# Feed-forward tiles of a routed transformer block issued between the last attention steps

## The edit

The first 24 feed-forward tiles are made full tiles that are known once 57 attention tiles are ranked: VectorE builds their row and expert tables ("early") between steps 60 and 62, and their rows are loaded from then on. Pieces of feed-forward tiles -3 to 5 are placed on each engine inside steps 64, 65 and 66 (`between`), and the tables of the other 48 tiles are built between tiles 6 and 12. The padding rows of the experts' regions are all written by the sync engine's queue, where GpSimd, the sync engine and ScalarE had shared them. The feed-forward output of TensorE goes to one PSUM bank (`o_ps`) instead of two in turn, and the transposed rows to `f_ps` instead of `m_ps`. The working copies of w2 get buffers of their own. The last attention tile leaves out the state update that nothing reads.

```diff
+EARLY = 24
+DRAIN_AT = TILES - UNROLL
+SEEN = DRAIN_AT - 3
...
-        w2_now = [wo_g[:, :, :].rearrange("p g e -> p (g e)")[:, k * CHUNKS * E:(k + 1) * CHUNKS * E] for k in range(4)]
+        w2_now = [sb(f"w2_now{k}", [P, CHUNKS * E])[:, :] for k in range(4)]
...
+        def drain(body, n, between=nothing):
+            body(n, n // UNROLL, n % UNROLL, lambda k: 0 <= n + k < TILES, between)
...
# sync engine
+            sp.wait_ge(s["early_steps"], EARLY_ROWS)
...
+            for k in range(4):
+                sp.wait_ge(scattered[k], 16 * ((SEEN - 1 - k) // 4 + 1))
+            for u in range(FUNROLL):
+                if u == 4:
+                    sp.wait_ge(s["o_ready"], TILES)
+                load_rows(first_row(u), u)
+            for j in range(FUNROLL, 2 * FUNROLL):
+                next_rows(j, j // FUNROLL, j % FUNROLL)
+            sp.wait_ge(s["table_steps"], PAD_I_KNOWN)
+            for e in range(EXPERTS):
+                at = sp.value_load(pad_i[0:1, e:e + 1], min_val=0, max_val=EXPERTS * REGION - P)
+                sp.dma_start(dispatch[bass.ds(at, P), :], pad_rows[:, :]).then_inc(s["pads_out"], 16)
...
# GpSimd
+            drain(step, TILES, lambda at: early(0, 3))
+            drain(step, TILES + 1, lambda at: early(3, 4))
+            drain(step, TILES + 2, lambda at: early(4, 5))
+            early(5, EARLY)
...
# ScalarE
-            act.wait_ge(s["table_steps"], TABLES_DONE)
+            act.wait_ge(s["early_steps"], EARLY_DONE)
             act.wait_ge(s["ffn_weights_in"], 16 * N_FFN_LOADS)
-            ffn_steps(act, ffn)
+            ffn_at(ffn, -3, -2)
+            fill = {"onT": (0,), "std2": (1, 2), "h2T": (3,)}
+            drain(step, TILES, lambda at: ffn_at(ffn, *((-1,) if at == "o" else fill[at])))
+            drain(step, TILES + 1, lambda at: ffn_at(ffn, 4))
+            ffn_at(ffn, 5)
+            ffn_steps(act, ffn, 6)
...
# VectorE
+            dve.wait_ge(s["rank_steps"], 4 * SEEN)
...
+            drain(step, DRAIN_AT)
+            early(v.tensor_tensor(ee[:, :, :], *cumulative(), ALU.mult))
...
+            drain(step, DRAIN_AT + 1)
+            early(v.reduce_sum(exps_all[:, js], behind[:, few, :], AX.X))
...
+            drain(step, DRAIN_AT + 2)
+            drain(step, DRAIN_AT + 3)
...
-                    v.tensor_tensor(y1[:, slot_ % 2, :], y_ps(slot_ % 2), w1_now[slot_ % 4][:, COL_B2:WW], ALU.add).then_inc(s["y_steps"], 1)
+                    v.tensor_tensor(y1[:, slot_ % 2, :], o_ps[:, 0:E], w1_now[slot_ % 4][:, COL_B2:WW], ALU.add).then_inc(s["y_steps"], 1)
...
+            ffn_at(ffn, -2)
+            fill = {"norm": (-1, 0), "xn2": (1, 2, 3)}
+            drain(step, TILES, lambda at: ffn_at(ffn, *fill[at]))
+            drain(step, TILES + 1, lambda at: ffn_at(ffn, 4))
+            drain(step, TILES + 2, lambda at: ffn_at(ffn, 5))
...
+            ffn_at(ffn, 6)
+            table(v.tensor_copy(n_t[:, :], n_s[:, :]))
+            table(v.tensor_tensor(ee[:, :, :], *cumulative(), ALU.mult))
+            table(v.reduce_sum(t_end[:, :], ee[:, :, :], AX.X))
+            ffn_at(ffn, 7)
...
# TensorE
-                    wait(pe, s["y_steps"], 3 * (m - 2) + 1)
+                    wait(pe, s["y_steps"], 3 * (m - 1) + 1)
                     for q in range(CHUNKS):
-                        last = mm(y_ps(u % 2), hidT[u % 2][:, q, :], w2_now[u % 4][:, q * E:(q + 1) * E],
+                        last = mm(o_ps[:, 0:E], hidT[u % 2][:, q, :], w2_now[u % 4][:, q * E:(q + 1) * E],
...
-            pe.wait_ge(s["table_steps"], TABLES_DONE)
-            ffn_steps(pe, ffn)
+            pe.wait_ge(s["state_done"], 2 * (TILES - 1))
+            ffn_at(ffn, -3, -2)
+            fill = {"oT": (-1,), "onT": (0,), "proj": (1, 2), "h2T": (3,), "gate": ()}
+            drain(step, TILES, lambda at: ffn_at(ffn, *fill[at]))
+            fill_next = {"h2T": (4,), "gate": (5,)}
+            drain(step, TILES + 1, lambda at: ffn_at(ffn, *fill_next[at]))
+            drain(step, TILES + 2)
+            ffn_steps(pe, ffn, 6)
```

More of the change, by code:

```diff
@@ L86, in adaln_block @@
         eps_ln = sb("eps_ln", [P, 1])
+        tile_row = sb("tile_row", [P, FTILES])
         lim_hi = sb("lim_hi", [P, GROUPS + 1])
@@ L155, in adaln_block @@
         ee = sb("ee", [P, EXPERTS, EXPERTS])
-        behind, jumps = (spare[:, k * 1024:k * 1024 + FTILES * EXPERTS]
-                         .rearrange("p (j e) -> p j e", e=EXPERTS) for k in range(2))
+        behind, jumps = (sb(n, [P, FTILES - EARLY, EXPERTS]) for n in ("behind", "jumps"))
+        full_at, cut, cut_off, used_next = (sb(n, [P, EXPERTS]) for n in ("full_at", "cut", "cut_off", "used_next"))
+        row_off = sb("row_off", [P, 1])
         valid, exps_all, rows_f, rows_a, nowhere = (sb(n, [P, FTILES]) for n in ("valid", "exps_all", "rows_f", "rows_a", "nowhere"))
@@ L188, in adaln_block @@
             "h2T_ready", "h2T_done", "gate_ready", "gate_steps", "rank_ready", "rank_steps",
-            "scat0", "scat1", "scat2", "scat3", "pads_out", "pads_out_sp", "pads_out_act", "table_steps",
+            "scat0", "scat1", "scat2", "scat3", "pads_out", "early_steps", "table_steps",
             *(f"xt{k}" for k in range(FUNROLL)), "w1_set", "w2_set", "xtT_ready", "xtT_done", "hid_ready", "hid_lo_done",
@@ L204, in adaln_block, with nothing @@
         SPREAD = {-3: (0,), -2: (1, 2), -1: (3, 4, 5, 6, 7)}
-        PAD_I_KNOWN, PADS_KNOWN, ROWS_KNOWN, TABLES_DONE = 1, 2, 21, 25
-        PADS_BY_POOL, PADS_BY_SP = range(0, 2), range(2, 5)
-        PADS_BY_ACT = range(5, EXPERTS)
+        EARLY_ROWS, EARLY_DONE = 11, 21
+        PAD_I_KNOWN, ROWS_KNOWN, TABLES_DONE = 1, 16, 18
         x_t = x.rearrange("b (n p) e -> (b n) p e", p=P).rearrange("t p e -> (t p) e")
         out_rows = out.rearrange("b s e -> (b s) e")
+        def nothing(at):
+            pass
+        def drain(body, n, between=nothing):
+            body(n, n // UNROLL, n % UNROLL, lambda k: 0 <= n + k < TILES, between)
         def steps(engine, body, first, last, lo=1):
@@ L222, in steps, with ffn_at, ffn_steps @@
                 body(n, n // UNROLL, n % UNROLL, lambda k, n=n: 0 <= n + k < TILES)
-        def ffn_steps(engine, body, lo=1):
-            last = FTILES // FUNROLL - 1
-            for m in range(-3, lo * FUNROLL):
+        def ffn_at(body, *ms):
+            for m in ms:
                 body(m, m // FUNROLL, m % FUNROLL, lambda k, m=m: 0 <= m + k < FTILES)
+        def ffn_steps(engine, body, first):
+            lo, last = EARLY // FUNROLL, FTILES // FUNROLL - 1
+            ffn_at(body, *range(first, lo * FUNROLL))
             with engine.Fori(lo, last) as i:
@@ L231, in ffn_steps @@
                     body(i * FUNROLL + u, i, u, lambda k: True)
[L232 to L237, removed]
+            ffn_at(body, *range(last * FUNROLL, FTILES + 1))
         def spread_ps(b):
@@ L351, in load_rows, with next_rows @@
                 sp.dma_start(xt[u][:, :], dispatch[bass.ds(at, P), :]).then_inc(xt_loaded[u], 16)
-            begin = [first_row(u) for u in range(4)]
+            def next_rows(j, i, u):
+                sp.wait_ge(s["res_done"], (i - 1) * FUNROLL + u + 1)
+                settled(sp)
+                sp.wait_ge(s["res_i_done"], (i - 1) * FUNROLL + u + 1)
+                settled(sp)
+                load_rows(first_row(j), u)
+            for k in range(4):
[10 more added lines that the diff above has]
+                sp.dma_start(dispatch[bass.ds(at, P), :], pad_rows[:, :]).then_inc(s["pads_out"], 16)
+            for j in range(2 * FUNROLL, EARLY):
+                next_rows(j, j // FUNROLL, j % FUNROLL)
+            sp.wait_ge(s["table_steps"], ROWS_KNOWN)
             for k in range(4):
                 sp.wait_ge(scattered[k], 16 * GROUPS)
[L355 to L360, removed]
-                for u in range(FUNROLL):
[L362 to L366, removed]
+            sp.wait_ge(s["pads_out"], 16 * EXPERTS)
+            with sp.Fori(EARLY // FUNROLL, FTILES // FUNROLL) as i:
+                for u in range(FUNROLL):
+                    next_rows(i * FUNROLL + u, i, u)
         @block.gpsimd
@@ L402, in _, with step @@
             pool.wait_ge(s["dve_setup"], SETUP_DONE)
-            def step(n, gr, u, exists):
+            def step(n, gr, u, exists, between=nothing):
                 def grp(k):
@@ L441, in step @@
                                     ALU.add).then_inc(s["h_steps"], 1)
+                if exists(-3) and not exists(0):
+                    between("slot")
                 if exists(-3):
@@ L451, in step @@
                                          in_=stage[k][:, :], in_offset=None).then_inc(scattered[k], 16)
[L452 to L458, removed]
+            steps(pool, step, FIRST, TILES - 1, lo=2)
             def add(j, u, i):
@@ L472, in store, with early @@
                                      oob_is_err=False).then_inc(stored[u], 16)
[L473 to L477, removed]
+            def early(first, last):
```

(128 more changed lines are left out.)

1 line of the change is left out of this document (removed).

## The computation

```python
h = layernorm(x) * (1 + ca) + sa
q, k, v = split(h @ qkv_w + qkv_b)                 # 16 heads of 8
qf, kf = relu(q @ proj), relu(k @ proj)            # 64 features per head
x = x + ga * ((qf @ cumsum(kf * v)) / (qf . cumsum(kf) + 1e-6) @ out_w + out_b)
h = layernorm(x) * (1 + cb) + sb
e = argmax(h @ gate_w.T + gate_b + expert_bias)    # one expert per token
x = x + gb * (relu(h @ w1[e] + b1[e]) @ w2[e] + b2[e])
```

## Where the time went without the edit

| | before |
|---|---|
| time, median of 3 runs | 801.65 us (801.11 to 805.78) |
| profiled execution: time, span | 802.66 us, 800.9 us |
| TensorE (PE) busy | 724.0 us, 90% |
| VectorE (DVE) busy | 603.1 us, 75% |
| ScalarE (ACT) busy | 514.5 us, 64% |
| GpSimd (POOL) busy | 376.5 us, 47% |
| mean granted TensorE clock | 0.969 |

### Its profile

The page is one execution under the profiler, slowest core; times in us unless marked ns, Lnnn a source line. Parts: engine busy times, 40 slices in busy tenths (PEclk is TensorE's granted clock), DMA queues, the critical chain, the costliest instruction groups (busy, mean ns, idle before and its releaser), DMA issues.

```text
span 800.9 us, 34097 instructions
## 1 busy us (share of the span) xinstructions
PE 724.0 (90%) x10144; PEld 607.6 (76%) x10144; DVE 603.1 (75%) x2346; ACT 514.5 (64%) x1444; POOL 376.5 (47%) x681
## 2 busy tenths in 40 slices
PE   4989899999999999999999999999998459999993
PEld 1567677777777777777877777777886359999993
DVE  6747588877777777877777777877787658888883
ACT  2356576767767676676766776676774147777771
POOL 2113344544444444544445444544443317777785
PEclk9989999999999999999999999999999579999997
DMA  2256543333333343333433333333332155555440
GB/s 70 63 123 167 150 106 90 101 92 100 95 95 94 89 104 91 98 90 91 104 90 99 92 93 101 97 89 93 97 93 63 67 157 144 147 137 141 130 139 13
DMA packets 118838, 81.99 MB, mean 102 GB/s; under 512 B 15887, under 2 KB 113441, under 8 KB 118800
## 3 DMA queue, kind: packets, MB, share of 16 engines
q1 hardware_dynamic: 111840, 63.20, 32.1%
q0 software_dynamic: 6528, 17.72, 6.1%
q10 hardware_dynamic: 432, 0.61, 0.2%
HBM read 49.87 MB, written 32.15 MB: 102 GB/s over the span
## 4 chain that ended last, share of the span: by engine, by line
PE 85%; issue 5%; DVE 3%; DMA 3%; SPq 2%; POOL 1%; ACT 0%; POOLq 0%; DVEq 0%; ACTq 0%
PE ring L992 16%; PE m_ps L935 9%; PE ring L1140 8%; PE ring L1023 8%; PE o_ps L1075 7%; PE o_ps L1068 6%; PE f_ps L1045 4%; PE o_ps L1150 4%; PE f_ps L1150 4%; PE m_ps L1003 4%; PE ring L1105 3%; PE m_ps L1085 3%; PE m_ps L1005 2%; PE m_ps L1004 2%; PE f_ps L1123 2%
## 5 line engine op out<-in xcount | busy, mean ns | idle before, releaser
L642 DVE TENSOR_TENSOR scoresT<-ring,causal 128x512 f32<-128x512 f32 x256 | 168.9, 681 | 8.5 <-PE ring L992 7.9
L992 PE MATMUL ring<-qfT,kfT 64*128 64x128 f32 x2048 | 149.9, 286 | 3.8 <-issue 3.2
L437 POOL TENSOR_TENSOR h_tmp<-xn,mod_bc 128x128 f32<-128x128 f32 x64 | 29.1, 455 | 241.3 <-DVE xn L739 193.0
L992 PEld LDWEIGHTS ring<-qfT,kfT 64*128 64x128 f32 x2048 | 125.7, 188 | 14.0 <-issue 4.5
L1023 PE MATMUL ring<-stack,proj_st 96*128 96x128 bf16 x1024 | 80.9, 223 | 7.0 <-DMA stack<-parts_dram 7.0
L450 POOL DMA_INDIRECT dispatch<-stage,slot_i x64 | 65.8, 1028 | 37.3 <-POOL stage L440 34.3
L470 POOL DMA_INDIRECT out_x<-spare,res_i x72 | 71.7, 996 | 23.1 <-issue 20.0
L1075 PE MATMUL o_ps<-scoresT,vaug 128*32 128x128 f32 x2048 | 81.0, 277 | 0.0
L1023 PEld LDWEIGHTS ring<-stack,proj_st 96*128 96x128 bf16 x1024 | 61.5, 99 | 24.3 <-issue 8.8
L530 ACT ACTIVATE qfT<-ring 128x512 f32<-128x512 f32 x128 | 68.5, 586 | 14.9 <-PE ring L1023 14.9
L522 ACT ACTIVATE kf<-ring 128x512 f32<-128x512 f32 x128 | 76.3, 598 | 1.6
(11 more groups left out here) (200 smaller groups left out, 1845.6 us busy)
## 6 DMA issues: line engine op xcount, KB each, us to landing
parts_dram<-parts SPq DMA_DIRECT2D x192, 64.0 KB
stack<-parts_dram SPq DMA_DIRECT2D x64, 192.0 KB
stack<-parts_dram SPq DMA_DIRECT2D x64, 128.0 KB
xt<-dispatch SPq DMA_DIRECT2D x36, 200.0 KB, 2.5
qfT<-dispatch SPq DMA_DIRECT2D x36, 200.0 KB, 2.5
x_in<-in_L_attn_x SPq DMA_DIRECT2D x64, 64.0 KB, 1.8
stack<-parts_dram SPq DMA_DIRECT2D x64, 64.0 KB
w_sb<-in_L_ffn_w SPq DMA_DIRECT2D x16, 256.0 KB, 3.4
```

Of the source, the lines that this page charges most:

```text
L642: v.tensor_tensor(scoresT[:, 4 * k:4 * k + 4, :], ring[:, (base + k) % 4, :].rearrange("p (j t) -> p j t", j=4), causal[:, None, :].to_bro ...
L992: last = mm(ring[:, (base + 2 * G + h) % 4, P * (j % 4):P * (j % 4) + P], kfT[rows, j, :], qfT[u % 2][rows, j, :], start=True, stop=True, ...
```

## Timing with the edit

Slower: a run takes 1.1% more time than it did.

The kernel after takes 811.70 us (median of 5 runs, 808.09 to 813.84) against 802.59 us of the kernel before: 1.0109 times as long, 95% interval 1.0079 to 1.0139. The change makes it 9.1 us slower, where 8.5 us less had been forecast. The profiled execution took 813.13 us with a span of 810.2 us, 9.3 us more than the span before.

What follows compares the result with a forecast made beforehand. The prediction took TensorE to bound the kernel before and after the change. A 26 us gain from the hole, less 8 (drain waits), 6 (table operations) and 3.5 (bank), gave 8.5 us: 793.0 us, range 784.0 to 802.0.

Steps and rivals of the forecast that it cites:

- bank: Feed-forward tiles: w2 matmuls wait for the previous tile's eviction in the single output bank; 0.05 us per tile, 3.5 us over 72.
- drain and its tables: Six tiles threaded through in-order engine chains: 8 us of TensorE waits; table operations between tiles 6 and 12: 3.5 us.
- hole: TensorE between last attention sums (623.6 us) and first feed-forward transpose (648.5 us): 24.9 us, 26 us with the slow clock.
- early tables: New table operations ahead of the last attention steps, forecast to cost about 2.5 us.
- The slow clock: First feed-forward tiles behind the hole: TensorE's lowered clock costs about 1 us more, counted as part of the 26 us.
- one sentence on how a loss could come: Strongest way to no gain or loss: single bank 0.2 us per tile, 14 us, and drain 12 us; about 808 us.

## Afterwards

### Why the prediction was wrong

The main cause of the measured outcome is the single PSUM bank for the feed-forward output. Put alone into the kernel before, it took that from 801.78 to 811.08 us, 9.3 us; taken out of the kernel after from the sixth tile on, it left 803.06 us, level with the kernel before. The change as made lost 9.1 us. Without the bank the rest of the change gains about as much as it gives back.

The forecast's miss is wider than the bank. Between the two profiled executions 8.5 us less had been forecast and 9.3 us more came, 17.8 us apart. All four terms of the sum were too favourable, by 5.7 us (bank), 4.7 us (drain and its tables), 4.3 us (hole) and 4.0 us (early tables); 0.9 us came back at the end of the kernel.

- **The bank: right mechanism, a third of its size.** The prediction read from two lines of the trace that the eviction of a tile ended at 722.92 us, just when TensorE started the next w2 matmuls, and put the wait at 0.05 us per tile, 3.5 us in all. Measured from tile 14 on: 9.2 us over 57 tiles, 0.16 us per tile. The step that failed is to take the two times of a schedule that had slack in it as the cost without the slack. With one bank the eviction is in a loop: it stands on VectorE behind a copy of w2 of 0.52 us and starts 0.15 us later than that ends; the w2 matmuls start 0.05 us behind the eviction's end; and the late matmuls put off the next tiles' first matmuls and ReLUs, and so the next copy and eviction. The loop is read from the order in the trace; in keeping with it, VectorE's idle time ahead of its ReLUs that is put down to the first matmuls is 9.3 us from 700 to 790 us with one bank and 4.9 us with two. With two banks the same eviction has a whole tile more of slack, and the tiles are back at 1.89 us. The Trainium skill (Perfetto Trace Analysis, Optimizing Tensor Performance, Matmuls) says that independent matmul groups should rotate through different PSUM banks so that the evacuation of one overlaps the matmuls of the next; the runs agree, at 2.04 us per tile with one bank and 1.88 us with two.
- **The early tables: right place to look, 2.5 us forecast, 6.5 us measured.** The forecast named no wait of TensorE for these operations, and in the trace their own time on VectorE is already 4.3 us. They stand ahead of the causal masks of the scores, on which TensorE waits. So attention step 60 lost 3.1 us (11.97 against 8.85 us) to 1.0 us of operations: TensorE's pause grew from 0.20 to 1.91 us, and the matmuls behind it were slower, at a granted clock of 0.79 in the 8 us around that. Moved behind the masks, the same operations cost 0.6 us, and the kernel took 806.15 us instead of 811.70.
- **The hole between attention and feed-forward: 26 us forecast, 21.7 us measured.** TensorE's first feed-forward transpose follows the last sums by 1.3 us, as thought. But the first w2 matmuls come 6.2 us after it, against 4.3 us before: pieces of the last attention tile and waits for them lie between. The slow clock, of which the forecast took about 1 us as won back, stayed: the granted clock was 0.50, the lower of its two levels, from 631.4 to 637.6 us, and 0.56 on average in the stretch that answers to it before.
- **The drain, that is, the last attention steps with feed-forward pieces between them, and its tables: 11.5 us forecast, 16.2 us measured in the first 14 tiles.** The prediction named the engines' fixed order as the cost. What it did not see is that each feed-forward piece on VectorE begins with a load of the expert number into a register. In the kernel before this load is hidden: in a steady tile the eviction follows the copy of w2 by 0.03 us. In the drain it stands bare behind other operations, with 0.4 to 1.0 us of idle time at ten places. Loaded ahead, in the kernel with a second bank and the early tables behind the masks, that idle time was gone and tiles 6 to 13 went from 20.7 to 15.8 us. But the tile behind them then waited 3.9 us for rows that are loaded behind the padding rows, where it had waited 1.2 us. The kernel went from 799.10 to 795.55 us, but in the two traces the time from the last attention sums to the end is the same, 170.0 us, so this gain is not shown to come from the loads. What is left of the 16.2 us was not taken apart further.

The prediction's one sentence on how a loss could come, the bank at 0.2 us per tile (14 us) and the drain at 12 us for about 808 us, came nearer. With its tables its drain makes 15.5 us, near the 16.2 us measured. But the bank cost less than 14 us, and the early tables and the hole, left as forecast there, made up for it; that it came near is in part luck. It had no chance of its own; all slowdowns of over 1% together were given 0.09. Of the terms, the bank was priced at the gap in the old schedule and the early tables below their own length, and neither at what the engine that waits for them loses.

### What to carry to other kernels

When an overlap costs a buffer, test the buffer alone in the old kernel first: here one bank less cost 9.3 us of 802, more than the rest of the change won in the best of the other kernels (6.2 us). Slack that is zero in the old schedule is not a small cost, as a wait that closes a loop repeats in every tile; work out the loop's period, with the operation that stands ahead of the eviction in it. Work put into a busy pipeline belongs where its engine is already waiting: here its place made 0.6 us out of 6.6. Idle time of VectorE behind operations that it waits for went when the register loads of the next piece stood ahead of them; look, as well, at what stands next in line, since here a wait for rows took most of that gain.

### What the runs showed of the hardware

- A load of a register from an on-chip buffer left VectorE idle for 0.74 us when it stood between an operation whose end was waited for and the next tile's eviction; moved ahead of that operation, the idle time was gone (652.24 + 0.55 us to 652.82 us). The profile put the idle time down to matmuls into another bank.
- After a pause of 1.91 us in TensorE the same state matmuls took 1.08 us instead of 0.64 us, and after one of 3.92 us eight w1 matmuls took 2.05 us instead of 1.06 us; the granted clock fell from 1.00 to 0.50, the lower of its two levels, from 595 to 598 us in the one case and stood there from 666 to 670 us in the other. A short wait thus cost more than its own length: attention step 60 grew by 3.1 us for a pause that was 1.7 us longer. Not every wait did so: in the kernel after TensorE waited nine times for evictions between 640 and 680 us, for up to 1.7 us each, and the granted clock stayed at 1.00.
